# Second attention: another order of sums, output and copy, and the keys' remainder formed by ScalarE and GpSimd

## What was changed

The sums' unit moves from step 2 to step 1, the output's from step 5 to the end of step 8, and the copy of the masked queries from step 6 to step 9. In step 10 the unit (the rows of the maxima) is formed ahead of the product with the values. The remainder of the keys (product plus bias less its bf16 part) was one operation of VectorE; now ScalarE writes the product with its bias to SBUF in float32, which frees the bank, and GpSimd subtracts the part there.

```diff
@@ -1134,6 +1134,7 @@
         s_kw, s_kl, s_mid, s_kp, s_hi = early.s_kw, early.s_kl, early.s_mid, early.s_kp, early.s_hi
         s_free = [sp.sem(f"free{r}") for r in range(BANKS)]
 
+        s_kr = sp.sem("kr")
         s_full, s_qm, s_qs, s_mp, s_S, s_exp, s_PV, s_ou, s_rc, s_dm, s_set = (
             sp.sem(n) for n in ("full", "qm", "qs", "mp", "S", "exp", "PV", "ou", "rc", "dm", "set"))
 
@@ -1145,14 +1146,14 @@
             for j in range(NCH):
                 if keys and j < NTH:
                     units[j].append(("keys", j))
-                if ends and j == 2:
+                if ends and j == 1:
                     units[j].append(("sums", 0))
                 if maxima:
                     units[j] += [("max", m + r) for r in range(MAXIMA[j])]
                     m += MAXIMA[j]
                 if maxima and 0 <= j - VALUES < 6:
                     units[j].insert(PLACE, ("values", j - VALUES))
-                if ends and j == 5:
+                if ends and j == 8:
                     units[j].append(("out", 0))
                 if maxima and j == 10:
                     units[j].append(("rows", 0))
@@ -1363,7 +1364,7 @@
                                                     start=True, stop=True)
                         last.then_inc(s_S, 1)
                     waiting = list(units[j])
-                    if j < 10 and waiting:
+                    if j != NCH - 1 and waiting:
                         form(waiting.pop(0))
                     if (j > 0 and has(b, 0, B - 1)) or (j == 0 and has(b, 1, B)):
 
@@ -1427,6 +1428,9 @@
                             act.wait_ge(s_kw[idx], 48 * (b + 2))
                             nc.scalar.activation(kparts[:, idx, 0, :], unit.ps[:, 0:KT], ACT.Identity,
                                                  bias=bk[:, 0:1]).then_inc(s_hi, 1)
+                            act.wait_ge(s_kp[idx], 3 * b + 6)
+                            nc.scalar.activation(krest[:, idx, :], unit.ps[:, 0:KT], ACT.Identity,
+                                                 bias=bk[:, 0:1]).then_inc(s_free[unit.bank], 1)
                         if unit.kind == "values":
                             unit.full(act)
                             if idx == 0 and has(b, 1, B):
@@ -1483,14 +1487,7 @@
                         step.wait()
                     for unit in units[j]:
                         R, kind, idx, freed = unit.ps, unit.kind, unit.idx, s_free[unit.bank]
-                        if kind == "values":
-                            continue
-                        if kind == "keys":
-                            dve.wait_ge(s_hi, 3 * (b + 2) + idx + 1)
-                            dve.wait_ge(s_kp[idx], 3 * b + 6)
-                            v.scalar_tensor_tensor(out=krest[:, idx, :], in0=R[:, 0:KT], scalar=bk[:, 0:1],
-                                                   in1=kparts[:, idx, 0, :], op0=ALU.add, op1=ALU.subtract
-                                                   ).then_inc(freed, 1)
+                        if kind == "values" or kind == "keys":
                             continue
                         unit.full(dve)
                         if kind == "max":
@@ -1527,7 +1524,7 @@
                             dve.wait_ge(s_dm, at + 4)
                             v.tensor_tensor(mparts[:, 2, :], mrest[:], mparts[:, 1, :], ALU.subtract
                                             ).then_inc(s_mp, 1)
-                    if j == 6 and has(b, -1, B - 2):
+                    if j == 9 and has(b, -1, B - 2):
                         if has(b, 1, B):
                             dve.wait_ge(s_S, NCH * b)
                         dve.wait_ge(s_qm, b + 2)
@@ -1556,6 +1553,10 @@
                         if unit.kind == "keys":
 
                             unit.read(pool)
+                            pool.wait_ge(s_hi, 3 * (b + 2) + idx + 1)
+                            nc.gpsimd.tensor_tensor(krest[:, idx, :], krest[:, idx, :], kparts[:, idx, 0, :],
+                                                    ALU.subtract).then_inc(s_kr, 1)
+                            pool.wait_ge(s_kr, 3 * b + idx + 1)
                             pool.wait_ge(s_kw[idx], 48 * (b + 2))
                             nc.gpsimd.tensor_tensor(kparts[:, idx, 1, :], krest[:, idx, :], zeros[:], ALU.add
                                                     ).then_inc(s_mid[idx], 1)
```

## The program it belongs to

```python
def xattn(x, context, Wq, bq, Wk, bk, Wv, bv, Wo, bo):      # x 32x56x128, context 32x1500x128
    q = split_heads(x @ Wq.T + bq)
    k = split_heads(context @ Wk.T + bk)
    v = split_heads(context @ Wv.T + bv)
    attn = softmax(einsum('bhnd,bhmd->bhnm', q, k) * 8 ** -0.5, axis=-1)
    o = einsum('bhnm,bhmd->bhnd', attn, v).transpose(0, 2, 1, 3).reshape(x.shape)
    return o @ Wo.T + bo
x = x + tanh(g_xattn[1]) * xattn(layernorm(x), ctx, ...)
```

## The kernel as it stood

| | before |
|---|---|
| median of 3 runs | 1492.15 us (1486.71 to 1492.22) |
| profiled execution | 1494.61 us, span 1492.8 us |
| PE busy | 1213.9 us (81%) |
| DVE busy | 975.4 us (65%) |
| ACT busy | 630.0 us (42%) |
| POOL busy | 435.4 us (29%) |
| 700 to 1200 us: PE, DVE, ACT, POOL busy | 467.7, 394.6, 277.6, 161.8 us |
| granted clock, 700 to 1200 us | 1.00 |

### Its profile

One profiled execution on the slowest core, in us unless ns is written; L12 is line 12 of the kernel. 1 busy time (PEld: TensorE's weight loads), 2 busy tenths in 40 slices (PEclk: granted clock), 3 DMA queues, 4 the chain that ended last, 5 costly groups with the idle time before them and its releaser, 6 DMA issues. The chain is left out here.

```text
span 1492.8 us, 37799 instructions
## 1 busy us (share of the span) xinstructions
PE 1213.9 (81%) x13724; PEld 776.5 (52%) x13725; DVE 975.4 (65%) x2219; ACT 630.0 (42%) x1023; POOL 435.4 (29%) x376
## 2 busy tenths in 40 slices
PE   4889873794478699999999999999999999935883
PEld 3456552563245455555555555555555555633652
DVE  4466567113686568878778778788788777585333
ACT  2111113342135355555555555555555555622331
POOL 0000004773222233232242242332332422004662
PEclk9899986897589899999999999999999999957997
DMA  7599955895257977787788777878877887030113
GB/s 204 193 312 316 302 141 148 187 221 131 81 145 154 242 141 158 159 160 161 160 158 159 162 162 150 168 155 157 169 161 159 162 157 153 13 85 24 39 39 92
DMA packets 275678, 232.90 MB, mean 156 GB/s; under 512 B 64770, under 2 KB 260618, under 8 KB 275501
## 3 DMA queue, kind: packets, MB, share of 16 engines
q1 hardware_dynamic: 270332, 221.90, 65.5%
q0 software_dynamic: 4480, 8.01, 2.2%
q10 hardware_dynamic: 816, 2.36, 0.5%
HBM read 180.51 MB, written 51.81 MB: 156 GB/s over the span
## 5 line engine op out<-in xcount | busy, mean ns | idle before, releaser
L1498 DVE TENSOR_REDUCE at_mx<-at_psR 112x1 f32<-112x500 f32 x768 | 481.1, 672 | 42.0 <-PE at_psR L1321 19.6
L1421 ACT ACTIVATE at_prob<-at_psS 128x896 f32<-128x896 f32 (+1 forms) x384 | 352.1, 917 | 177.8 <-PE at_psS L1361 173.8
L1321 PE MATMUL at_psR<-all_kst,at_qmx 96*128 96x500 bf16 x768 | 262.0, 383 | 27.3 <-POOL at_qmx L1571 10.4
L1361 PE MATMUL at_psS<-at_qst,all_kst 120*128 120x112 bf16 (+1 forms) x3072 | 217.9, 214 | 8.5 <-DVE at_qst L1513 7.9
L1379 PE MATMUL at_psO<-at_prob,at_val 128*17 128x112 f32 x6144 | 222.9, 263 | 0.6 <-ACT at_prob L1421 0.4
L1361 PEld LDWEIGHTS at_psS<-at_qst,all_kst 120*128 120x128 bf16 (+1 forms) x3072 | 180.7, 100 | 58.6 <-issue 31.0
L1560 POOL TENSOR_TENSOR at_kparts<-at_krest,at_zeros 128x500 bf16<-128x500 f32 x90 | 112.1, 1246 | 331.0 <-DVE at_krest L1491 331.0
L1379 PEld LDWEIGHTS at_psO<-at_prob,at_val 128*17 128x17 f32 x6144 | 125.1, 97 | 126.9 <-issue 105.8
L1437 ACT COPY at_val<-at_psR 128x256 f32<-128x256 f32 (+2 forms) x224 | 73.3, 342 | 224.8 <-PE at_psR L1329 224.8
L1329 PE MATMUL at_psR<-all_c_wvT,at_ctxT 128*128 128x128 f32 (+1 forms) x768 | 122.4, 282 | 16.0 <-DVE at_mx L1498 15.2
L1571 POOL TENSOR_TENSOR at_qmx<-at_qraw,at_qmask 96x896 bf16<-96x896 bf16 x32 | 60.2, 1881 | 253.8 <-DMA at_qraw<-q_parts 245.1
(11 more groups left out here) (264 smaller groups left out, 1478.2 us busy)
## 6 DMA issues: line engine op xcount, KB each, us to landing
all_kst<-k_parts SPq DMA_DIRECT2D x96, 375.0 KB, 6.8
k_parts<-at_kparts SPq DMA_DIRECT2D x270, 125.0 KB
vi_side<-in_ctx SPq DMA_DIRECT2D x32, 768.0 KB, 7.4
vi_ctxT<-in_ctxT SPq DMA_DIRECT2D x16, 1500.0 KB, 8.1
all_kst<-k_parts SPq DMA_DIRECT2D x96, 250.0 KB, 7.3
at_ctxT<-in_ctxT SPq DMA_DIRECT2D x32, 750.0 KB, 4.8
all_kst<-k_parts SPq DMA_DIRECT2D x96, 125.0 KB, 8.1
ff_w<-in_L_w SPq DMA_DIRECT2D x32, 256.0 KB, 6.4
```

Source lines behind the costliest of these rows:

```text
L1321: last = nc.tensor.matmul(R[:, 0:KT], qmx[w][:, PW * p:PW * p + P], kst[w][0:SR, p, KT * i:KT * i + KT], start=True, stop=True)
L1361: last = nc.tensor.matmul(psS[0:n, j % 2, p // 4, PW * (p % 4):PW * (p % 4) + PW], kst[u][:, p, P * j:P * j + n], qst[u][:, PW * p:PW * p ...
L1421: nc.scalar.activation(prob[j % 2][0:n, :].rearrange("p (a q) -> p a q", a=2), psS[0:n, j % 2, :, 0:QW // 2], ACT.Exp).then_inc(s_exp, 1)
L1498: v.reduce_max(mx[:, i, p:p + 1], R[0:PW, 0:KT], axis=AX_X).then_inc(freed, 1)
```

## On the chip

Change in run time: +2.2%.

The changed kernel takes 1524.70 us (median of 4 runs, 1516.10 to 1525.73); the kernel before, run beside it, 1489.78 us. The ratio is 1.022 (95% interval 1.018 to 1.027): the change costs 35 us where 23 us less were forecast. (In the table of before, ACT's busy time from 700 to 1200 us should read 277.5 us; and of a turn's 12 steps eleven take 128 keys and the last takes 92.)

The account below looks back on a forecast made before the run. The prediction took VectorE to set the pace of steps 3 to 8. Net 1.7 + 0.3 - 1.2 = 0.8 us a turn, 23 us over about 29 turns, takes 1492 to about 1469 us, between 1445 and 1495.

Parts of the forecast that it names:

- GpSimd has time enough, since it idles for 186 of 500 us: Key blocks: GpSimd's third pass, some 1.2 us for each of three, fits its idle time; the masked queries' copy is late enough.
- The pace of steps 3 to 8 is set by VectorE: Second attention's steady turns: TensorE fills three banks and waits for VectorE's 672 ns reductions, 22 in a 16.5 us stretch.
- 1.7 us and 0.3 us leave that stretch: Up to the next turn's last maximum: 1.7 us of output, copy and small waits go; the stretch begins 0.3 us sooner.
- the 0.3 us: Start of the stretch: sums one step earlier and three fewer VectorE key passes let it begin about 0.3 us sooner.
- Output and copy return 1.2 us behind the last maximum: After the last maximum: output and copy precede the last write of the queries' operand, delaying next scores by 1.2 us.
- The 0.88 used in the sum: Copy of the masked queries on VectorE: taken to last 876 ns, part of the 1.2 us.
- 0.8: Net saving claimed for each turn of the second attention, 0.8 us, over about 29 full turns.
- The rival that the forecast had named: Steps 0 to 2: ScalarE overloaded, banks free later, TensorE stalls; some 0.5 us a turn lost, 1507 us; slower: 0.16.

## Afterwards

### Why the forecast failed

The forecast was 1469 us, between 1445 and 1495; the changed kernel took 1524.7 us.

**The main cause.** The keys' remainder moved to ScalarE and GpSimd, and GpSimd's subtraction, 1.14 us for each of three key blocks, makes the third block ready about 3.2 us later in each turn (from the copy of the sums to the first stacked load, which brings a third of the split keys back from DRAM, 12.05 us before, 15.24 after, and 11.80 with the subtraction left out). The store of that block, the queries' load and the first stacked load stand in one queue and shift with it. The load of the next context, 750 KB behind them in the same queue, doesn't shift with them: it waits only for the copy of the values, and the new order brings it even 1.5 us nearer to the copy of the sums (20.56 us before, 19.03 after). So the stacked load starts 3.8 us ahead of it on average instead of 8.5; 3.2 us of this come from GpSimd's later blocks and 1.5 from the new order, which does no harm by itself. Both loads are under way together: the stacked one has landed 0.6 us before the context's is issued in the kernel before, and 4.6 us after it in the changed one. The context lands after 7.6 us instead of 4.7 (medians), and the first keys' product of the next turn, made from it, waits 1.66 us on average (0.07 before). With that one subtraction left out, and all else of the change in place, the kernel took 1445.9 us instead of 1524.7. With the new order alone and no third pass it took 1442.3 us, and with the keys' remainder alone 1533.7. Moving five sixths of the stacked load behind the context's brought the context's landing back to 4.8 us and the time to 1506.8, although GpSimd was as late as ever. (The kernel before took 1489.8 us beside the changed kernel and 1496.1 us beside these four.)

**GpSimd has time enough, since it idles for 186 of 500 us: this is the step that failed.** The forecast put GpSimd's third pass at nothing. In the runs it cost some 79 us, the difference between the changed kernel and the same kernel without that pass. The idle time was real, but it lay before the work, and the work has a deadline behind it. What counted was when its last pass ends, for the store that waits for it and for all that stands behind this store in the queue. The forecast looked no further than the copy of the masked queries.

**The pace of steps 3 to 8 is set by VectorE, and 1.7 us and 0.3 us leave that stretch: right in their sum.** With the order alone, the time from the copy of the sums to the last maximum fell from 22.69 to 20.67 us, by 2.02. The forecast had put a part of the 0.3 us down to VectorE's three passes over the keys that fall away. They gave nothing here: with them gone too, and GpSimd's third pass left out, that time was 20.68 us.

**Output and copy return 1.2 us behind the last maximum: too much.** With the order alone (24 turns, 560 to 1200 us) the time from the last maximum to the next copy of the sums grew by 0.35 us (4.78 to 5.13). The copy takes 0.37 us there. The 0.88 used in the sum was a mean over copies that in step 6 often ran beside GpSimd's masking of the queries (0.37 to 2.01 us, median 0.70); and the output's operation now lies in part in the 0.39 us in which VectorE had waited for TensorE's product. So the order alone was worth 1.67 us a turn, not 0.8: the forecast was too low for the half that works, and blind to the half that fails.

**The rival that the forecast had named: an exponential and two key passes, 2.3 us of ScalarE in steps of 2.1 us, hold TensorE up. Its time of 1507 us came nearer than the forecast, but for a cause that isn't there.** With ScalarE's second pass and without GpSimd's third the kernel took 1445.9 us, within 4 us of the kernel without either.

**What the late context also costs.** Without the subtraction a turn lasts 25.80 us, with it 28.74, 2.94 us more, of which the wait is 1.66. Two further terms are seen in the changed kernel's trace. TensorE's granted clock falls behind most of the longer waits, to 0.96 on average from 700 to 1200 us where it was 1.00 before. By that the lower clock can account for at most about 1.1 us of a turn (an estimate: 4% of its 28.7 us). Windows of 4 us around a wait of 3.23 us that ended at 787.5 (busy us and count of each engine, granted clock, DMA share, GB/s; a DMA packet counts whole where it starts, so the share can be above 1):

```profile
784.00:788.00 4.00, 0.77 (x8) 0.43 (x5) 0.00 (x0) 0.92 (x1) 0.00 (x0) 0.98 1.15 157
788.00:792.00 4.00, 4.00 (x29) 1.65 (x27) 1.07 (x2) 1.79 (x3) 1.13 (x1) 0.59 1.08 176
792.00:796.00 4.00, 4.00 (x53) 2.53 (x53) 1.72 (x3) 3.05 (x5) 3.65 (x4) 1.00 0.08 15
```

At 0.59 it ran most of the middle window at 1.2 instead of 2.4 GHz: 29 matmuls there against 53 in the next. These are not the same matmuls; but a wait of 1.43 us that ended at 846.3 left the clock at 1.00, and from 846 to 850 us there were 45. The Trainium skill's page "TensorE: Matmul & The Clock Gate" describes this in Part 1 as a gate that follows TensorE's activity and passes every pulse or half of them; the two levels are what these rows show.

The other term: the queries' load is late with the rest, so GpSimd masks them just when VectorE splits the maxima, and from the last maximum to the next scores it is 3.35 us on average, against 3.02 without the subtraction. In one turn the cast that takes 0.17 us took 1.42, from 924.64 to 926.06, and GpSimd's operation ran to 926.03. Its mean went from 172 to 476 ns:

```profile
L1522 DVE CAST at_mparts<-at_nmx 112x8 bf16<-112x8 f32 x18 | 3.1, 172 | 0.6
```

```profile
L1519 DVE CAST at_mparts<-at_nmx 112x8 bf16<-112x8 f32 x17 | 8.1, 476 | 0.6
```

The Trainium skill's page "SBUF — State Buffer", section "SBUF: two separate sides", calls the pair of ports that VectorE and GpSimd share an "exclusive lock": where VectorE's instruction needs that pair, whichever of the two started first has it for its whole instruction. The cast that ends with GpSimd's operation agrees with that. VectorE's reductions were not slower: 674 ns each from 700 to 1200 us, 672 before. How the 1.28 us beside the wait split between the clock, this delay and the times at which banks come free was not measured apart.

### What to carry to other kernels

Before you give work to an idle engine, follow its last result through the queue that waits for it, to the next large load: idle time in front of the work says nothing about the deadline behind it. Time the halves of a change apart when they touch different limits: here the new order alone saved 54 us, and with the keys' move added the same kernel lost 35. And where an operation is to move, take its duration from instances whose neighbours are like its new ones, not from the mean: the copy took 0.37 us in its new place, where its mean had been 0.88.

### What the runs showed of the hardware

- A load of 750 KB landed in 4.7 to 5.1 us (medians) when 750 KB of stacked loads had been issued 6.5 us or more ahead of it (4.7 at 8.5 us ahead in the kernel before, 4.8 at 6.5 with the order alone, 5.1 at 6.7 without the subtraction), and in 7.6 us when they were 3.8 us ahead. More traffic was not the reason: the mean rate of the core was 160 GB/s in the kernel before and 152 in the changed one. At 5.4 us ahead (the keys' remainder alone) TensorE waited for the context in 15 of 22 turns.
- A copy of 96x896 bf16 by VectorE took 0.37 to 0.39 us undisturbed and up to 2.01 us in the kernel before, beside GpSimd's masking: that copy started at 984.15 and ended at 986.16, and the masking ran from 984.04 to 985.91. A copy that started 0.11 us ahead of a masking (1040.21, 1040.32) took 0.38 us.
